# A two-layer kernel of mixed experts, recurrence and attention: first chunk of the second layer between the first layer's expert blocks, and recurrence steps with buffers of their own

**Profile.** The page is one execution under the profiler, slowest core; times in us unless marked ns, Lnnn a source line. Parts: engine busy times, 40 slices in busy tenths (PEclk is TensorE's granted clock), DMA queues, the critical chain, the costliest instruction groups (busy, mean ns, idle before and its releaser), DMA issues.

```text
span 983.8 us, 16032 instructions
## 1 busy us (share of the span) xinstructions
PE 851.8 (87%) x5472; PEld 645.3 (66%) x5472; DVE 582.8 (59%) x1552; ACT 392.8 (40%) x642; POOL 326.0 (33%) x318
## 2 busy tenths in 40 slices
PE   3379999955999489837999899899989998999998
PEld 2279988855899489824665466566655665655665
DVE  4444457743777286568564377666786576747432
ACT  1034445422444145312434555345535544455332
POOL 1660061047103720074451232123323222233554
PEclk9999999986999699967998999899999999999999
DMA  9732120013111310212321111111111111222332
GB/s 338 283 97 66 36 84 20 22 49 100 40 36 41 110 38 27 67 46 75 102 91 33 43 56 44 45 54 56 44 56 47 52 55 41 58 66 76 121 122 71
DMA packets 60791, 71.59 MB, mean 73 GB/s; under 512 B 5908, under 2 KB 40228, under 8 KB 60712
## 3 DMA queue, kind: packets, MB, share of 16 engines
q1 hardware_dynamic: 50296, 58.73, 18.6%
q0 software_dynamic: 4096, 8.40, 2.8%
q10 hardware_dynamic: 6320, 3.43, 1.2%
HBM read 55.99 MB, written 14.55 MB: 72 GB/s over the span
## 4 chain that ended last, share of the span: by engine, by line
PE 41%; DVE 7%; ACT 2%; issue 2%; DVEq 0%
PE py L737 10%; PE pexp L808 2%; PE pmax L783 2%; PE pg L588 2%; PE pu L588 2%; PE pg L589 2%; PE pg L590 2%; PE pmax L785 2%; PE pc L823 2%; PE pu L590 2%; PE pu L589 2%; PE pexp L810 2%; PE pexp L588 1%; DVE mpad L1355 1%; PE pexp L590 1%
## 5 line engine op out<-in xcount | busy, mean ns | idle before, releaser
L1035 POOL TENSOR_TENSOR hid<-hid,wbc 128x512 f32<-128x512 f32 x128 | 164.8, 1289 | 326.0 <-DVE hid L1313 325.7
L737 PE MATMUL py<-hid,w_dn 128*128 128x512 f32 x256 | 134.6, 610 | 0.0
L884 ACT ACTIVATE gate<-pg 128x512 f32<-128x512 f32 x92 | 54.8, 596 | 141.9 <-PE pg L650 141.9
L1210 DVE TENSOR_TENSOR hid<-pu,gate 128x512 f32<-128x512 f32 x92 | 63.3, 688 | 81.3 <-ACT gate L884 52.6
L650 PE MATMUL pu<-xT,wcur 128*128 128x128 f32 x736 | 102.5, 284 | 5.0 <-DVE hid L1210 2.5
L650 PE MATMUL pg<-xT,wcur 128*128 128x128 f32 x736 | 104.0, 287 | 2.8 <-ACT xT L867 2.7
L1022 POOL DMA_INDIRECT yk<-sorted_y,slots x64 | 62.2, 971 | 131.3 <-DMA sorted_y<-yb 112.2
L678 PE MATMUL py<-wf,hid 128*128 x736 | 99.1, 278 | 0.9 <-DVE yb L1217 0.6
L650 PEld LDWEIGHTS pu<-xT,wcur 128*128 128x128 f32 x736 | 93.7, 199 | 7.8 <-issue 4.1
L650 PEld LDWEIGHTS pg<-xT,wcur 128*128 128x128 f32 x736 | 95.3, 202 | 5.0 <-ACT xT L867 4.2
L1313 DVE SCALAR_TENSOR_TENSOR hid<-pu,b,gate 128x512 f32<-128x512 f32 x96 | 71.8, 747 | 38.0 <-ACT gate L916 33.1
(11 more groups left out here) (229 smaller groups left out, 1638.1 us busy)
## 6 DMA issues: line engine op xcount, KB each, us to landing
wbc<-w_scr SPq DMA_DIRECT2D x128, 256.0 KB, 3.2
wf<-in_wf SPq DMA_DIRECT2D x8, 768.0 KB, 12.2
xb<-sorted_x SPq DMA_DIRECT2D x20, 256.0 KB, 3.0
sorted_y<-yb SPq DMA_DIRECT2D x20, 256.0 KB, 2.3
wg<-in_wg SPq DMA_DIRECT2D x4, 768.0 KB, 12.6
sorted_x<-mpad ACTq DMA_DIRECT2D x2, 1472.0 KB, 21.9
x<-in_x SPq DMA_DIRECT2D x4, 256.0 KB, 12.3
sorted_x<-n_tm,slots POOLq DMA_INDIRECT x64, 2.2
```

The costliest lines, as they stand in the source:

```text
L737: nc.tensor.matmul(py[:, :], w_dn[:, i, :], hid[:, n % 4, :], start=False, stop=i == E1 - 1).then_inc(down_mm, 1)
L884: nc.scalar.activation(gate[:, n % 2, :], pg[0][:, :], ACT.Silu).then_inc(f_silud, 1)
L1035: nc.gpsimd.tensor_tensor(hid[:, n % 4, :], hid[:, n % 4, :], wbc[:, n % 4, :], ALU.mult).then_inc(weighted, 1)
L1210: tt(hid[:, n % 4, :], pu[0][:, :], gate[:, n % 2, :], ALU.mult).then_inc(f_muld, 1)
```

**Timings so far.**

| | before |
|---|---|
| median of three runs | 986.95 us (986.49 to 990.49) |
| profiled execution, its own time | 985.59 us |
| its span | 983.8 us |
| TensorE (PE) busy | 851.8 us, 87% |
| VectorE (DVE) busy | 582.8 us, 59% |
| ScalarE (ACT) busy | 392.8 us, 40% |
| GpSimd (POOL) busy | 326.0 us, 33% |

**Reference program.**

```
x: 8 x 256 tokens of 128 features, float32 (2048 tokens)
x = x + 0.5 * moe8(layernorm(x))          # F1: 8 experts of width 512, top 2, silu gate
x = x + recurrence(layernorm(x))          # A
x = x + 0.5 * moe8(layernorm(x))          # F2: the same weights as F1
x = x + 0.5 * moe16(layernorm(x))         # G1: 16 experts of width 128, top 4 out of 2 of 4 groups, biases
x = x + attention(layernorm(x))           # B: 16 heads of 8, ALiBi, causal, sequences of 256
x = x + 0.5 * moe16(layernorm(x))         # G2: the same weights as G1

recurrence: kz, hx = split(x @ W_f.T + b_f, 2)      # 192 each
            h[t] = sigmoid(-kz) * h[t-1] + sigmoid(kz) * g(hx)   # (computed in logs by the reference)
            g(v) = v + 0.5 if v >= 0 else sigmoid(v);  h[-1] = 0.5;  y = h @ W_down.T
```

**Change tried.**

- The experts of F get `hid` and `gate` buffers of their own, G's weights are loaded straight into buffers that F doesn't use (`w_in`, `w_dn`) and split when loaded, and all waits of G for the last block of F2 are dropped. G1's first chunk sums its experts in bank `pg1` (`EARLY`) and not in `py`, which F holds; only the last two G chunks use two pairs of gate and up banks (`DOUBLED`), where before all did that do not run beside attention.
- The normalised rows for F and the recurrence are kept as float32 (`ln_copy`), and router logits and recurrence projections are one float32 product each instead of three split ones. `ln_hi` and `ln_lo` remain for G and attention, with room for two chunks (`XN`).
- The recurrence packs its 384 columns in three projections of 128, with a bank each, and its gates, halves, values, inputs and scans are separate pieces with buffers for both parts.
- In `place()` of several pieces that can begin equally soon, the one with the longest chain of work behind it goes first; G's products get a malus of 40 us (`BONUS`).
- All of x is loaded ahead of the small tensors and weights; the clearing of `vpad` waits for the last block of F2.

```diff
+EARLY = (0,)
+DOUBLED = range(6, 8)
...
-        for k in range(2):
-            m = 2 * c + k
-            lane += [(("rec_project", c, k), [("ln_lo", "A", c), ("setup",)] + [("rec_project", c - 1, 1)] * (c > 0)),
-                     (("rec_gates", c, k), [("rec_project", c, k)] + [("rec_scan",) + divmod(m - 1, 2)] * (m > 0)),
-                     (("rec_input", c, k), [("rec_gates", c, k)]),
-                     (("rec_scan", c, k), [("rec_input", c, k)] + [("rec_down", c - 1)] * (c > 0))]
-        lane += chain([("rec_down", c), ("rec_add", c)], ("rec_scan", c, 1))
+        for i in range(3):
+            lane += [(("rec_project", c, i), [("ln_copy", "A", c), ("setup",)]),
+                     (("rec_gates", c, i), [("rec_project", c, i)] + [("rec_down", c - 1)] * (c > 0))]
+            if i:
+                k = i - 1
+                lane += [(("rec_keep", c, k), [("rec_gates", c, i)]), (("rec_half", c, k), [("rec_gates", c, i)]),
+                         (("rec_value", c, k), [("rec_half", c, k)]), (("rec_input", c, k), [("rec_value", c, k), ("rec_keep", c, k)]),
+                         (("rec_scan", c, k), [("rec_input", c, k)])]
+        lane += [(("rec_down", c), [("rec_scan", c, 0), ("rec_scan", c, 1)]), (("rec_add", c), [("rec_down", c)])]
...
-            [(("w_split", q), [("f_down", N0[-1] - 1), ("wg",)]) for q in range(4)]]
+            [(("w_split", q), [("wg",)]) for q in range(4)]]
...
-                     + ([("g_down", n - 4)] if n >= 4 else [last_f])))
+                     + ring("g_down", n, 4)))
     out.append(muls)
-    out.append([(("g_wbc", n), [("route_out", n // E1), last_f] + ring("g_weigh", n, 4)) for n in range(total)])
+    out.append([(("g_wbc", n), [("route_out", n // E1)] + ring("g_weigh", n, 4)) for n in range(total)])
...
+BONUS = dict(g_gate=-40., g_up=-40., g_down=-40.)
...
+def urgency(queues):
+    after, wanted = {}, {}
+    for e, queue, _ in queues:
+        for i, (p, wants) in enumerate(queue):
+            for w in wants:
+                after.setdefault(w, []).append((p, HOP + LANDING.get(w[0], 0.0)))
+                wanted[p] = wanted.get(p, 0) + (w[0] in ENGINE_OF)
+            if i:
+                after.setdefault(queue[i - 1][0], []).append((p, 0.0))
+                wanted[p] = wanted.get(p, 0) + 1
+    pieces = [p for _, queue, _ in queues for p, _ in queue]
+    order = [p for p in pieces if not wanted.get(p)]
+    for p in order:
+        for q, _ in after.get(p, ()):
+            wanted[q] -= 1
+            if not wanted[q]:
+                order.append(q)
+    assert len(order) == len(pieces), (len(order), len(pieces))
+    out = {}
+    for p in reversed(order):
+        out[p] = LENGTHS[ENGINE_OF[p[0]]][p[0]] + max([out[q] + hop for q, hop in after.get(p, ())], default=0.0)
+    return out
...
-            pick.append(next(h for h in heads if h[0] <= soon))
+            pick.append(max((h for h in heads if h[0] <= soon), key=lambda h: (urgent[h[1][1][h[1][2]][0]] + BONUS.get(h[1][1][h[1][2]][0][0], 0.))))
...
-            def logits(stage, c, e, off):
-                pe.wait_ge(ln_hi, nth("ln_hi", stage, c))
-                pe.wait_ge(ln_lo, nth("ln_lo", stage, c))
+            def f_logits(stage, c):
+                pe.wait_ge(ws_in, 16)
+                pe.wait_ge(ln_copied, nth("ln_copy", stage, c))
+                take("pb", (f_lg, nth("f_lg", stage, c)))
                 for t in range(TI):
-                    s = slice(c * CT + t * P, c * CT + (t + 1) * P)
-                    last = mm3(pb[:, t * e:(t + 1) * e], n_hi[:, s], n_lo[:, s], ws_hi[:, off:off + e], ws_lo[:, off:off + e])
-                return last
-            def f_logits(stage, c):
-                pe.wait_ge(ws_split, 1)
-                take("pb", (f_lg, nth("f_lg", stage, c)))
-                logits(stage, c, E0, 512).then_inc(f_logit, 1)
+                    last = nc.tensor.matmul(pb[:, t * E0:(t + 1) * E0], rows_of(stage, c)[:, t * P:(t + 1) * P], ws[:, 512:520],
+                                            start=True, stop=True)
+                last.then_inc(f_logit, 1)
...
-            def rec_project(c, k):
+            def rec_project(c, i):
+                pe.wait_ge(ln_copied, nth("ln_copy", "A", c))
+                until = (rec_got, nth("rec_value", c, i - 1)) if i else (rec_sig, nth("rec_gates", c, 0))
+                take(("pa", "pb", "pg1")[i], until)
                 pe.wait_ge(setup_dve, 1)
-                pe.wait_ge(ln_hi, nth("ln_hi", "A", c))
-                pe.wait_ge(ln_lo, nth("ln_lo", "A", c))
-                m = 2 * c + k
-                take("pa", (rec_sig, 3 * m + 1))
-                take("pb", (rec_in, m + 1))
-                for i, bank in enumerate((pa, pb)):
-                    o = (2 * k + i) * P
-                    last = mm3(bank[:, :], ws_hi[:, o:o + P], ws_lo[:, o:o + P], a_hi[:, :], a_lo[:, :])
-                last.then_inc(rec_mm, 1)
+                w = (ws[:, 0:P], ws[:, P:2 * P], w_rest[:, :])[i]
+                nc.tensor.matmul((pa, pb, pg[1])[i][:, :], w, rows_of("A", c), start=True, stop=True).then_inc(rec_mm, 1)
...
-                nc.scalar.activation(gate[:, n % 2, :], pg[0][:, :], ACT.Silu).then_inc(f_silud, 1)
-            def rec_gates(c, k):
-                m = 2 * c + k
+                nc.scalar.activation(f_gt[:, n % 2, :], pg[0][:, :], ACT.Silu).then_inc(f_silud, 1)
+            def rec_gates(c, i):
                 act.wait_ge(setup_dve, 1)
-                act.wait_ge(ws_split, 1)
-                act.wait_ge(rec_mm, m + 1)
-                if m:
-                    act.wait_ge(rec_h, m)
-                nc.scalar.activation(r_z, pa[:, :], ACT.Tanh, bias=bf_2[:, 2 * k:2 * k + 1], scale=0.5).then_inc(rec_sig, 1)
-                nc.scalar.activation(r_g, pb[:, :], ACT.Tanh, bias=bf_2[:, 2 * k + 1:2 * k + 2], scale=0.5).then_inc(rec_sig, 1)
-                act.wait_ge(rec_sig, 3 * m + 2)
-                nc.scalar.activation(r_a, r_z, ACT.Copy, bias=0.5, scale=-0.5).then_inc(rec_sig, 1)
+                act.wait_ge(rec_mm, nth("rec_project", c, i))
+                if i == 0 and c:
+                    act.wait_ge(rec_y, c)
+                nc.scalar.activation((r_a, r_g, r_both)[i], (pa, pb, pg[1])[i][:, :], ACT.Tanh, bias=bf_2[:, i:i + 1],
+                                     scale=0.5).then_inc(rec_sig, 1)
+            def rec_keep(c, k):
+                act.wait_ge(rec_sig, nth("rec_gates", c, 2 * k))
+                out, tanh = ((r_a, r_a), (r_a2[EH - P:P, :], r_both[0:EH - P, :]))[k]
+                nc.scalar.activation(out, tanh, ACT.Copy, bias=0.5, scale=-0.5).then_inc(rec_kept, 1)
...
+            def rec_half(c, k):
+                dve.wait_ge(rec_sig, nth("rec_gates", c, k + 1))
+                ts(value[k], value[k], 0.5, 0.5, ALU.mult, ALU.add).then_inc(rec_half_done, 1)
+            def rec_value(c, k):
+                dve.wait_ge(rec_half_done, nth("rec_half", c, k))
+                bank, bias = ((pb[:, :], bf_up[:, 0:1]), (pg[1][EH - P:P, :], bf_up[EH - P:P, 1:2]))[k]
+                stt(value[k], bank, bias, value[k], ALU.add, ALU.max).then_inc(rec_got, 1)
             def rec_input(c, k):
-                m = 2 * c + k
-                dve.wait_ge(rec_sig, 3 * (m + 1))
-                link(ts(r_g, r_g, 0.5, 0.5, ALU.mult, ALU.add))
-                stt(r_g, pb[:, :], bf_up[:, 2 * k + 1:2 * k + 2], r_g, ALU.add, ALU.max).then_inc(rec_in, 1)
-                dve.wait_ge(rec_in, m + 1)
-                link(stt(r_g, r_z, 1.0, r_g, ALU.add, ALU.mult))
+                dve.wait_ge(rec_kept, nth("rec_keep", c, k))
+                dve.wait_ge(rec_got, nth("rec_value", c, k))
+                stt(value[k], keep[k], 1.0, value[k], ALU.subtract, ALU.mult).then_inc(rec_in, 1)
             def rec_scan(c, k):
-                if c:
-                    dve.wait_ge(rec_y, c)
+                dve.wait_ge(rec_in, nth("rec_input", c, k))
                 for b in range(NB):
                     s = slice(b * SEQ, (b + 1) * SEQ)
-                    last = nc.vector.tensor_tensor_scan(r_h[k][:, s], r_a[:, s], r_g[:, s], 1.0, ALU.mult, ALU.add)
+                    last = nc.vector.tensor_tensor_scan(state[k][:, s], keep[k][:, s], value[k][:, s], -0.5, ALU.mult, ALU.add)
...
             load_x(0)
-            sp.dma_start(arena[:, 0:536], ws_d).then_inc(ws_in, 16)
-            load_x(1)
+            sp.dma_start(ws[:, :], ws_d).then_inc(ws_in, 16)
+            for c in range(1, CH):
+                load_x(c)
             for dst, src in smalls:
                 sp.dma_start(dst, src).then_inc(smalls_in, 16)
             for e in range(E0):
                 sp.dma_start(wf[:, e, :], wf_d[e]).then_inc(wf_in, 16)
-            for c in range(2, CH):
-                load_x(c)
             for q in range(4):
-                sp.dma_start(wg[:, 4 * q:4 * q + 4, :].rearrange("p e n -> p (e n)"), wg_d[q]).then_inc(wg_in, 16)
+                s = slice(4 * q, 4 * q + 4)
```

(141 more changed lines are left out.)

204 lines of the change are left out of this document (102 added, 102 removed).

**Estimate beforehand.** TensorE was taken to bound the kernel, busy for 851.8 of 983.8 us. Gains of 11 + 7 + 20 + 12 + 4 = 54 us, less 6 allowed for attention, gave 987 - 48 = 939 us, range 908 to 966.

**Effect.** Faster: a run takes 6.7% less time than it did.

| | before | after |
|---|---|---|
| median | 986.7 us (984.2 to 990.5, 4 runs) | 920.9 us (919.3 to 922.4, 4 runs) |
| ratio | | 0.933, 95% interval 0.9295 to 0.9365 |
| span of the profiled execution | 983.8 us | 920.0 us |
| mean granted TensorE clock | 0.949 | 0.974 |
| TensorE busy | 851.8 us | 828.4 us |

A forecast was written before the change was run, and what follows sets the result against it.

The forecast's parts named there:

- The step that failed: Attention stages, TensorE busy 477 of 500 us: the new order by following work rearranges them and can lose 6 us.
- The gaps before the scatters: Two TensorE gaps, from 211 and 325 us: overlapped recurrence steps ready routing about 12 us earlier, taking back 11 and 7 us.
- The boundary: Gap after 400 us, second layer starting cold: its first chunk's 16 experts fit between the second half's blocks, taking back 20 us.
- The clock: Three gaps with granted clock 0.59, 0.62 and 0.77: running on at full clock gives perhaps 12 us.
- Plain products: Router and recurrence: plain products in place of three split ones save about 4 us.
- The opening: Start of the kernel: it keeps its loads and scatters; no gain was counted.
- The way to the other side: Attention stages: new order or single gate-bank pair costs 60 us in stalls, ending at 993 us; slower by over 0.5%: 0.07.

**Why the direction and the range held, and the sum behind them did not.**

I forecast 939 us, a gain of 48, with a range of 908 to 966; measured were 920.9 us against 986.7, a gain of 65.8.

**The main cause.** The kernel gained mainly because the new order rule (the piece with the longest chain of work behind it first, the second layer's products put back by 40 us) and the work that the change frees and shortens act together. With the rule alone the kernel took 965.1 us, with everything but the rule 975.6: apart they gain 21.7 and 11.2 us, together 65.8, so half of the gain is their joint effect. The largest part of the gain shows at the boundary of the layers: between F2's last block and the sum of the second layer's first chunk passed 83.7 us before and 44.2 after, and TensorE, busy there for 59.1 of 83.7 us at a granted clock of 0.80, was busy for 41.5 of 44.2 at 1.00, with the second layer's products beside the last gathers of F2. The early start of the second layer is the smaller share: with it alone taken back the kernel took 938.8 us, 17.9 more than the change. No run has the rule and the early start without the rest, so how much of the joint effect is theirs isn't shown.

**The step that failed** was to count the new order, by the work that follows a piece, as a cost of 6 us in the attention stages, and as nothing elsewhere. This term alone was 20 us off, more than the whole miss of 18. It gained there: from the first chunk's sum to the end 487.5 us became 473.5, and the order rule put alone into the kernel before gave that same 473.5. And the rest depended on it: without it the change was worth 11 us. The old rule, given leave to start the second layer early, placed 14 experts ahead of F2's last block, which then ended at 434.1 us in place of 402.3, and its gathers had little beside them (TensorE busy for 20.9 of 40.3 us). I argued from what the change allows TensorE to do, and not from which piece the rule would then choose.

**The gaps before the scatters: right mechanism, size too large.** I estimated that overlapping the recurrence's steps saves 6 us a chunk, so that the scatters begin earlier and 11 + 7 us of TensorE's idle time before F2's two halves are taken back. A pair of chunks went from 36.6 to 30.5 us, 3 us a chunk. The scatters did begin 10.8 us earlier (206.9 to 196.1 us), near the 12 I had said, since the pieces behind the recurrence moved up too. But F1's last block also ended 1.8 us earlier, and the idle times went from 19.70 to 10.89 us and from 11.87 to 9.63: 8.8 + 2.2 = 11.0 us, not 18. With the overlap alone taken back the kernel took 928.2 us, 7.3 more than the change.

**The boundary: 20 us of idle time taken back, about right in size, not in place.** Idle time of TensorE between F2's end and the first sum was 83.7 - 59.1 = 24.6 us, and is 44.2 - 41.5 = 2.7: 21.9 us. That part also got 17.6 us shorter in busy time, partly because products of four experts had been moved ahead of F2's end and partly by the clock. I had argued that all 16 experts of the first chunk fit between the blocks of F2's second half. Only four were put there, and where more were, F2 ended later: at 434.1 us with 14 experts under the old order rule, at 436.2 with 19 when the new rule didn't put the second layer's products back, against 402.3. What filled the gap was the work kept back to run beside the gathers. Without any expert between the blocks the kernel took 930.3 us, 9.4 more; of this only 1.9 us are idle time at the boundary, and most is idle time before F2's end, where the whole layout had shifted.

**The clock: right in its direction.** 12 us for running on at full clock can't be separated by a run. The mean granted clock rose from 0.949 to 0.974; in the gaps before F2's halves it still fell, to 0.68 and 0.71 of full (the mean of stretches at 2.4 GHz and at 1.2), after TensorE had stood still, and at the boundary it was 1.00 and no longer 0.80. What it gives back shows between two variants with the same products: from F2's end to the first sum TensorE was busy for 55.2 us at a clock of 0.91 with the second layer waiting for F2, and for 50.7 at 1.00 with only its experts held back. All busy time fell by 23.4 us; less the plain products (6.7 us by the next paragraph) some 17 are left for the clock, an estimate. The Trainium skill, in "TensorE: Matmul & The Clock Gate", section "What's actually happening", says that "the default state is throttled, and activity releases the throttle"; the traces agree at these gaps, since the low clock (0.68 and 0.71) goes with the idle stretches and 1.00 with the filled one.

**Plain products: some more than I gave.** I had given 4 us for router and recurrence together. A chunk's router logits took TensorE 1.34 us before (195.66 to 197.00) and 0.88 after (186.03 to 186.91), and in the opening, at half that pace, 2.55 (13.40 to 15.95) and 1.71 (14.00 to 15.71); for four chunks of each kind that is 5.2 us. A chunk's recurrence projections took 1.48 + 1.47 us before and 2.58 after, 1.5 us for four chunks. The sum of 6.7 us is an estimate from single chunks, and of busy time; no run took these products alone.

**The opening: a small miss.** I had said that the opening keeps its loads and scatters, and gave it nothing. The first block began at 54.9 us before and 50.7 after. Before, the third and fourth chunk's rows came late, and on TensorE their routing stood in front of the first block: its last count began at 51.5 us. Now that count is over at 37.2 us, and only the scatters are waited for. I read this from the traces and ran nothing on it.

The way to the other side that I had thought the strongest, stalls in all attention stages from the new order and from the single pair of gate banks, did not come: TensorE was idle there for 487.5 - 462.2 = 25.3 us before and 473.5 - 455.7 = 17.8 after.

What stays open is how the 26.3 us between the order rule alone (965.1) and the change without its early start (938.8) split between the recurrence, the earlier loads of x, the plain products and the new banks; of the recurrence's overlap it is known that the whole change loses 7.3 us without it. Open is also what the single pair of gate banks costs: with everything but the order rule the last part took 499.8 us, 12.3 more than before, and no run tells the banks from the old order there. And since every variant is laid out anew, the shares named here are those of whole layouts: with the second layer waiting for F2, for instance, the idle time before F2's first half was 25.5 us and before its second 2.0, against 10.9 and 9.6, though TensorE has nothing of the second layer to do there.

**What to carry to other kernels.**

Where a list scheduler fixes the order, taking away a dependence and changing the rule are one change: freed work placed first come, first served delayed the long chain and gave back all but 11 of 66 us. Keep the freed work in hand as filling for the stretch where another engine is the limit (here GpSimd, with its gathers): putting the second layer's products back by 40 us in the rule was worth 20.8 us. Price such a change by the stretch between two events that both kernels have, with the order that the rule really gives, before crediting idle time.

**What the runs showed of the hardware.**

Nothing here was against what the trace of before had shown. One thing that I had not weighed: an indirect transfer costs GpSimd 0.95 us and mostly another 0.3 until the next. From the first to the last of a half's 16 gathers, with one normalisation among them, passed 21.1 us before (420.1 to 441.2 us), and 39.5 after (406.2 to 445.7), where 15 weightings of 1.27 to 1.30 us stand among them too. Beside them TensorE had work for 41.5 of 44.2 us.

At the very start the profile's granted clock doesn't fit the pace of the products: it reads 1.00 over the first 62 us of both kernels, though TensorE stood still for 39 to 40 of them, and a chunk's four transpositions took about 1.09 us there and 0.60 later. The means over the whole span (0.949 and 0.974) hold this stretch too.
